# Cross attentions on TensorE: another order for the four products of a step

## The diff under test

In steps that have both, PE gets the products in the order score of head 0, key of head 1, score of head 1, key of head 0. Before it was score 0, score 1, key 0, key 1. Operands, banks, waits and the number of products are the same; the signal that both keys are done now rides on the key of head 0. The 6 last steps of each attention, which have no scores, and the scores before the loop keep their order. In the second attention two transposes near the end stood between scores and keys, in a step that has no scores.

```diff
+                def score(m, h):
                     u, p, qt = m // 4, m % 4 // 2, m % 2
                     b, gp = place(u)
                     if qt == 0:
                         pe.wait_ge(*qT_ok(k, u + 1))
+                    if m:
+                        pe.wait_ge(*xm_ok(k, 2 * m + h - 1))
+                    pe.matmul(ps[:, 4 + h, :], v("qt%d" % (u % 2))[rows(h), p * S + qt * P:p * S + (qt + 1) * P],
+                              kx[rows(h), gp, b * S2:(b + 1) * S2], start=True, stop=True)\
+                      .then_inc(xs_ok.sem, 1)
...
-                def keys(j):
+                def key(j, h):
                     u, kt = j // KT, j % KT
                     b, gp = place(u)
                     if kt == 0:
                         pe.wait_ge(*qM_ok(k, u + 1))
                     c = b * S2 + kt * P
-                    for h in range(2):
-                        mm = pe.matmul(ps[:, 2 * (j % 2) + h, :], kx[rows(h), gp, c:c + P],
-                                       v("qm%d" % (u % 2))[rows(h), :], start=False, stop=True, skip_group_check=True)
-                    mm.then_inc(xk_ok.sem, 1)
+                    return pe.matmul(ps[:, 2 * (j % 2) + h, :], kx[rows(h), gp, c:c + P],
+                                     v("qm%d" % (u % 2))[rows(h), :], start=False, stop=True, skip_group_check=True)
+
+                def both(m, j):
+
+                    score(m, 0)
+                    key(j, 1)
+                    score(m, 1)
+                    key(j, 0).then_inc(xk_ok.sem, 1)
...
                     if j + AHEAD < 4 * NU:
-                        scores(j + AHEAD)
+                        both(j + AHEAD, j)
+                        continue
...
-                    keys(j)
+                    key(j, 0)
+                    key(j, 1).then_inc(xk_ok.sem, 1)
```

More of the change, by code:

```diff
@@ L886, in turn @@
                     mm.then_inc(done.sem, 1)
-                def scores(m):
+                def score(m, h):
                     u, p, qt = m // 4, m % 4 // 2, m % 2
@@ L892, in scores @@
                         pe.wait_ge(*qT_ok(k, u + 1))
-                    for h in range(2):
[L894 to L898, removed]
+                    if m:
[3 more added lines that the diff above has]
+                      .then_inc(xs_ok.sem, 1)
+                def scores(m):
+                    for h in range(2):
+                        score(m, h)
                 def key_masks(j):
```

## The computation

```python
scores = jnp.einsum('bsgrd,btgd->bgrst', xq, xk) * scale + mask   # q 256, t 512
probs = jax.nn.softmax(scores, axis=-1)
out = jnp.einsum('bgrst,btgd->bsgrd', probs, xv)
x = x + out.reshape(B, S, 512)
```

## The kernel as it stood

| | |
|---|---|
| time, median of 3 runs | 835.19 us (834.5 to 839.43) |
| the profiled execution: time, span | 829.27 us, 827.5 us |
| PE busy | 701.7 us (85%) |
| VectorE busy | 515.6 us (62%) |
| ScalarE busy | 427.0 us (52%) |
| GpSimd busy | 236.6 us (29%) |
| score products L896, PE | x256, 80.3 us |
| key products L919, PE | x256, 60.3 us |
| row maxima L1882, VectorE | x256, 166.8 us, idle before them 70.6 us |
| stretch 285 to 305 us | PE busy 20.00 us, VectorE 13.60 us, ScalarE 14.60 us, granted clock 1.00 |
| chain that ended last | PE 71%, VectorE 15%, ScalarE 6%, GpSimd 5% |

### One profiled run, no edit

The page is one execution under the profiler, slowest core; times in us unless marked ns, Lnnn a source line. Parts: engine busy times, 40 slices in busy tenths (PEclk is TensorE's granted clock), DMA queues, the critical chain, the costliest instruction groups (busy, mean ns, idle before and its releaser), DMA issues.

```text
span 827.5 us, 13544 instructions
## 1 busy us (share of the span) xinstructions
PE 701.7 (85%) x5154; PEld 446.8 (54%) x5154; DVE 515.6 (62%) x1252; ACT 427.0 (52%) x601; POOL 236.6 (29%) x389
## 2 busy tenths in 40 slices
PE   4898575699998999997887866739899999969988
PEld 4674353588673444443566535425344444459876
DVE  5585858845466766663667455676576668463561
ACT  3586636466333776665124564521267766644430
POOL 6116314143420101011630332242011132174910
PEclk9858687599996999999899775959599999979999
DMA  9910003100003000000020000000500011023301
GB/s 223 377 58 2 1 1 86 32 1 2 0 10 122 2 2 1 2 2 1 1 91 1 1 1 1 0 0 1 178 2 2 2 46 46 1 67 99 104 0 51
DMA packets 19320, 33.51 MB, mean 40 GB/s; under 512 B 3136, under 2 KB 12760, under 8 KB 19000
## 3 DMA queue, kind: packets, MB, share of 16 engines
q1 hardware_dynamic: 19256, 32.65, 12.6%
HBM read 31.60 MB, written 1.05 MB: 39 GB/s over the span
## 4 chain that ended last, share of the span: by engine, by line
PE 71%; DVE 15%; ACT 6%; POOL 5%; issue 3%; DVEq 0%; POOLq 0%; ACTq 0%
PE ps L908 8%; PE ps L896 8%; PE ps L933 7%; PE ps L1059 5%; PE ps L805 5%; PE ps L885 4%; PE ps L919 4%; PE ps L1085 3%; PE ps L755 3%; PE ps L847 3%; PE ps L1003 2%; PE ps L738 2%; PE ps L595 1%; POOL p L2109 1%; PE ps L622 1%
## 5 line engine op out<-in xcount | busy, mean ns | idle before, releaser
L1882 DVE CUSTOM_DVE_ANT_0 junk<-ps,mask_q 128x512 bf16<-128x512 f32 x256 | 166.8, 689 | 70.6 <-PE ps L896 69.4
L1417 ACT ACTIVATE px<-ps 128x1024 f32<-128x1024 f32 x128 | 131.2, 1025 | 49.8 <-PE ps L919 46.1
L896 PE MATMUL ps<-kx,qt 50*128 50x512 f32 x256 | 80.3, 524 | 5.0 <-DVE qst L1882 4.0
L908 PE MATMUL ps<-mask,ident 128*32 128x512 bf16 x1024 | 80.9, 393 | 0.0
L933 PE MATMUL ps<-px,vx 128*32 128x256 f32 x1024 | 78.0, 381 | 0.6 <-ACT px L1417 0.6
L2207 POOL CAST mh<-qst 128x8 fp32r<-128x8 f32 x32 | 7.2, 224 | 215.8 <-DVE qst L1882 215.8
L2265 POOL TENSOR_TENSOR wlo<-wraw,whi 128x448 fp32r<-128x448 f32 (+2 forms) x52 | 56.0, 1111 | 19.7 <-ACT whi L1133 19.7
L510 PE MATMUL ps<-identr,xn 128*128 128x128 f32 x128 | 28.8, 376 | 38.2 <-DVE xn L1527 37.4
L919 PE MATMUL ps<-qm,kx 50*128 50x512 f32 x256 | 60.3, 412 | 0.0
L896 PEld LDWEIGHTS ps<-kx,qt 50*128 50x128 f32 x256 | 32.5, 193 | 47.6 <-DVE qst L1882 24.7
L1059 PE MATMUL ps<-whi,xqT 128*128 128x448 f32 x128 | 49.1, 384 | 6.0 <-DVE inter L2025 5.5
(11 more groups left out here) (306 smaller groups left out, 1538.8 us busy)
## 6 DMA issues: line engine op xcount, KB each, us to landing
wraw<-in_wg SPq DMA_DIRECT2D x4, 896.0 KB, 4.8
wraw<-in_wu SPq DMA_DIRECT2D x4, 896.0 KB, 5.8
mw<-in_mw SPq DMA_DIRECT2D x2, 1552.0 KB, 6.3
wraw<-in_wd SPq DMA_DIRECT2D x4, 768.0 KB, 4.5
gq<-in_gq SPq DMA_DIRECT2D x4, 688.0 KB, 15.2
uq<-in_uq SPq DMA_DIRECT2D x4, 688.0 KB, 18.6
dq<-in_dq SPq DMA_DIRECT2D x3, 768.0 KB, 21.6
mst<-in_maskT SPq DMA_DIRECT2D x4, 512.0 KB, 11.1
```

The source lines that it names most:

```text
L896: pe.matmul(ps[:, 4 + h, :], v("qt%d" % (u % 2))[rows(h), p * S + qt * P:p * S + (qt + 1) * P], kx[rows(h), gp, b * S2:(b + 1) * S2], star ...
L908: pe.matmul(ps[rs, 2 * (j % 2) + h, :].rearrange("p (n q) -> p n q", n=2), v("ident3")[:, :], v("mask3")[:, kt * (P // SLOT) + c:kt * (P / ...
L1417: act.activation(v("px%d" % (j % 4))[:, :, :], ps[:, bank:bank + 2, :], ACT.Exp)\
L1882: dve.tensor_tensor_reduce(v("junk")[:, h, :], ps[:, 4 + h, :], v("mask_q")[:, qt, :], 1.0, -3.0e38, ALU.add, ALU.max, qst[:, b * QT + qt, ...
```

## On the chip

The edit saved 1.0% of the run time.

| | before | changed order |
|---|---|---|
| timed when the change was made | 834.85 us, median of 4 | 825.34 us, median of 4 (824.25 to 825.92) |
| ratio, 95% interval | | 0.9899 (0.9856 to 0.9942) |
| timed again, one common chip | 833.83 us, median of 30 | 829.72 us, median of 10 |
| ratio, 95% interval | | 0.9947 (0.9916 to 0.9978) |
| profiled execution: time, span | 829.27 us, 827.5 us | 825.20 us, 823.5 us |

The changed kernel is faster.

A forecast was written before the change was run, and what follows sets the result against it. PE was taken as the limit in the attention stages, a step being as long as its PE queue. Waits of 7.3 us less 1.5 us not won gave 5.8 us: 835.2 - 5.8 = 829.4 us, between 825.5 and 836.

The forecast's parts named there:

- The count of the waits: Attention loops: 58 changed steps in each of two attentions give about 29 waits of score 1, 0.25 us each, 7.3 us.
- What is not won: Score 1's weight load, still held until 0.25 us, may be partly exposed: 0.05 us per wait, 1.5 us taken off.
- VectorE should not become the limit: Attention steps: VectorE has 1.3 us of maxima inside a 1.65 us step and gets the second score 0.33 us later.
- The pairs stay one of each half: Attention steps without the wait: products still pair one of each array half, so these steps should keep their length.
- The danger named as the strongest way to a slower kernel: Key 1, score 1 neighbouring on one half break the overlap: 116 steps lose 0.1 us each, 841 us; over 1% slower 0.11.
- score 1 be wanted later than its bank comes free: Step with the wait: key 1 goes first, score 1 is wanted at 0.33 us, its bank comes free at 0.25 us.

## Afterwards

### Why the prediction was right in its mechanism and close in its size

In each step PE has four products. Score 0 and score 1 are queries by keys of the two heads, for which VectorE takes the row maxima; key 0 and key 1 are keys by queries, for the exponential. Those of head 0 use rows 0 to 49 of the PE array (half 0), those of head 1 rows 64 to 113 (half 1). The next step begins with its mask products. The loops are the stretches of the two cross attentions from the first value product to the last, 254.4 us together before.

The forecast was 829.4 us, 5.8 us below 835.2 us, with a range from 825.5 to 836 us. The first comparison, 4 executions each, gave 825.34 us, 9.5 us below and 0.16 us under the low end of the range; the second, with 10 executions of the changed kernel beside 30 of the kernel before, 829.72 us, 4.1 us below. Between them stands what the traces show of the change itself, 5.0 us in the two loops.

**The main cause.** In one step of each unit PE had to hold score 1 for 0.25 us, because VectorE frees its PSUM bank 0.6 us after that of score 0, while PE wanted both at once. From the kernel before, the two maxima ahead of the step at 302.34 us, which free one bank each when they end:

```profile
301.84 0.08 DVE L1882 DVE_READ_ACCUMULATOR2_ANT qst<- 128x1 f32 x1
...
302.45 0.08 DVE L1882 DVE_READ_ACCUMULATOR2_ANT qst<- 128x1 f32 x1
```

The changed order lets half 1 work on key 1 first, so score 1 is wanted 0.34 us into the step, and the step shrinks from 1.90 to 1.66 us. That it is this wait, and not the order as such, is shown by taking the wait away on VectorE (maximum over 256 of the 512 keys in the loop): against the kernel before, the loops then shrink by 7.7 us in the old order and 8.0 us in the new one, and the orders are equal.

**The count of the waits, 29 of 0.25 us, 7.3 us.** Right: the trace of the kernel before has 28 steps in which score 1 starts 0.25 us or more after score 0, and without any wait the old order's loops are 7.7 us shorter.

**What is not won, 0.05 us per wait, 1.5 us.** This term was too small: four units fell from 33.12 to 32.42 us, 0.17 us each and 5.1 us over 29 units, so 0.08 us per wait and 2.2 us were not won. Its reason was half right. The load of score 1 is still held by the wait until 0.25 us, as forecast, and costs 0.02 us in that step (masks after 0.68 us instead of 0.66 us). The larger part is a wait that wasn't foreseen: the step behind the shortened one, which was clear before, is now 0.09 us late in every second unit (masks after 0.75 us). The prediction said that VectorE should not become the limit; in that step PE waits for it again, because the step before it became 0.24 us shorter.

**The pairs stay one of each half, so the other steps keep their length.** The forecast came true, its premise was not needed. In the order score 0, key 0, score 1, key 1 the neighbours share a half, and still both scores started at 301.42 us and both keys at 301.76 us, the pace of the kernel before. Each half takes its own products in order and did not wait for those that stand between them for the other. The danger named as the strongest way to a slower kernel, a broken overlap worth 11.6 us, did not come about in any order tried here. What matters is what stands first on half 1: with key 1 first (score 0, key 0, key 1, score 1) the loops took 248.7 us, with score 1 first 255.6 us.

**Where the halves are not independent.** The prediction let score 1 be wanted later than its bank comes free. That condition matters for half 0 too, since key 0 stands behind score 1. A wait for a semaphore holds the load of what stands behind it on the other half as well: in the changed kernel key 0's weights, loaded 0.10 us into a clear step, come 0.26 us into the step with the wait. Where the wait lasted until 0.61 us into the step (at 701.07 us), key 0 started with score 1 at 701.68 us.

The Trainium skill (TensorE: Matmul & The Clock Gate, The mechanism) says that matmuls start and end in program order and that only weight loads are pulled ahead, where the row groups differ or the load goes to the background weight buffer. The loads of the changed order agree: those of score 0 and key 1, on different rows, both start at 301.66 us. For starts the first half is not what these traces show: in score 0, key 0, key 1, score 1 a key starts 0.01 us after score 0 and the masks come after 0.68 us, although in strict order they would come after 1.0 us (starts at 0, 0.33 and 0.67 us). The measurement decides. For ends the traces do not contradict it: in that kernel key 1 alone signals to ScalarE for both keys, and ScalarE started 0.76 us after key 1, not 0.44 us as after the keys of the kernel before. The same skill's page TensorEngine Tiling (Array Packing), Key Properties, says that tiles operate independently, and with that these traces agree as long as no product waits for a semaphore.

**The size of the timed difference.** 9.5 us was not the change's worth, and 4.1 us is too little. Executions of the one changed program ran from 823.96 to 834.94 us, and its two traces show granted clocks of 0.72 and 0.63 in the same untouched stretch. In the second comparison the clock of each execution is on record: the changed kernel had a median of 0.870, the kernel before 0.876, and the kernel before loses about 4.7 us for each 0.01 of clock. On a common clock the changed kernel lies 6.6 us below, by this estimate, where its loops are 5.8 us shorter; the kernel with score 1 last lies 5.8 us below, with loops 5.7 us shorter. In the first comparison the changed kernel's clocks were higher, 0.878 to 0.884; those of the kernel before are on record only for its profiled execution (0.880), so what made the rest of the 9.5 us is not shown. The statement that stands is 5 to 6.6 us, 0.6 to 0.8%, which lies in both intervals (4.8 to 12.0 us, 1.8 to 7.0 us). That the second median lies 0.3 us from the forecast of 829.4 us is partly luck: the medians fell by 4.1 us and not by 5.8, and the kernel before took 833.83 us there and not 835.2.

### What to carry to other kernels

Where a consumer frees two buffers one after the other, ask for them one after the other: put a ready product ahead of the one whose buffer comes free last, in the same half of the array and at least as long as the wait (0.34 against 0.25 us here), and leave the first alone. Moving ready work ahead of both gained nothing measurable (832.50 against 833.83 us). When small products use different rows of the array, write down each half's queue by itself; the order between the halves did not set the pace, but a wait for a semaphore held both. And where the clock of other stages moves a time by 1%, judge a change of 0.6% by the length of its own stage, and compare executions at equal granted clock.

### What the runs showed that was not expected

A product may start before an earlier one of the program when it uses the other half of the array: score 1 started with score 0, with key 0 standing between them and starting 0.34 us later. The completion signals seem to keep the program's order even so (ScalarE 0.76 us after key 1, where 0.44 us is usual).

Taking 0.24 us out of one step brought a wait of 0.09 us into the next one, in every second unit. With the shorter maximum it was gone.

The granted clock of the same program differed by 0.09 between two executions in 60 to 120 us (0.72 and 0.63), and the spans by 6.5 us (823.5 and 830.0 us) though the loops differed by 1.6 us the other way. At equal clock the medians that had stood 2.5 us apart (827.25 and 829.71 us, old and new order with the short maximum) came within 0.7 us.
